# Rotation products in one row, one PSUM bank per unit, two triangle tiles and a shifted solve in the within-chunk stage

### Which function is being tuned?

```python
qr = _l2norm(_rotary(q, cos, sin)) * scale      # q, k: 8 heads x 64; one rotation per head and mode
kr = _l2norm(_rotary(k, cos, sin))
g = jnp.log(jnp.clip(tg * rho, 1e-06))
...
def step(S, inp):                               # over the 512 tokens
    q_t, k_t, v_t, b_g, b_beta = inp
    S = S * jnp.exp(b_g)[..., None, None]
    kv = jnp.einsum('mbhk,mbhkv->mbhv', k_t, S)
    dv = (v_t[None] - kv) * b_beta[..., None]
    S = S + k_t[..., :, None] * dv[..., None, :]
    o_t = jnp.einsum('mbhk,mbhkv->mbhv', q_t, S)
    return (S, o_t)
```

### What does the change do?

The parts get tiles of their own for keys and for queries, and VectorE makes all eight products of a quarter in one row. The two PSUM tiles of the projections are divided by unit and no longer by part; TensorE projects per unit, the queries behind the products of the quarter before, and SyncE loads x for the queries in each quarter. The second damping of a quarter moves behind the products of the next. There are two tiles `ea`; A is transposed inside the first quarter of the next group, ScalarE copies all eight banks, and the solve is shifted: its first rows come at the end of that quarter, its last eight rows in the first quarter of the group after. The turning of T follows five quarters behind. SyncE's order in a quarter is new, and the store of P comes a quarter later. Cut to its core:

```diff
-        part = [[sb(f"part{u}{x}", [P, GB, LO, C]) for x in range(2)] for u in range(2)]
+        part_k, part_q = ([[sb(f"{n}{u}{x}", [P, GB, LO, C]) for x in range(2)] for u in range(2)] for n in ("part_k", "part_q"))
...
-        p_x = [ps(f"p_x{x}", [P, 2, GB, C]) for x in range(2)]
+        p_x = [ps(f"p_x{u}", [P, 2, GB, C]) for u in range(2)]
...
+        SOLVE_FIRST = (range(23, 31), range(7, 10), range(13, 15), range(18, 23))
+        SOLVE_THEN = (range(1, 7), range(10, 13), range(15, 18), range(0))
+        OLD, NEW = 2, 1
...
-            def quarter(g, j, r, following, beyond, behind=None, last=False):
-                grp = g * NCH + j
+            def store_p(grp, r, n):
+                for u in range(2):
+                    wait(p_ready[u], n + 1)
+                sp.dma_start(s["od"][grp].rearrange("p (b x) -> p b x", b=GB)[:, :, bass.ds(r * (CQ * C), CQ * C)],
+                             p_form[:, :, :, :, :].rearrange("p b u i t -> p b (u i t)")).then_inc(p_stored, 16)
+            def quarter(grp, r, following, beyond, before, behind=None):
                 n = grp * QUARTERS + r
                 if following:
+                    wait(k_projected[1], n + 1)
+                    load_xk(*following[:2])
+                    wait(q_projected[1], n + 1)
+                    load_xq(*following[:2])
+                if beyond is not None:
                     for u in range(2):
-                        wait(d_done[u], n + 1)
-                        load_d(*following, u)
-                    wait(k_projected, n + 1)
-                    load_xk(*following[:2])
-                    if last:
-                        wait(q_projected, n + 1)
-                        load_xq(*following[:2])
-                if behind is not None:
-                    store_t(behind)
+                        wait(k_multiplied[u], n + 1)
+                        wait(q_multiplied[u], n + 1)
+                    load_tables(beyond, r, n + QUARTERS)
+                if following:
+                    wait(d_done[0], n + 1)
+                    load_d(*following, 0)
+                if before:
+                    store_p(*before, n - 1)
                 for u in range(2):
                     wait(k_placed[u], n + 1)
                     wait(q_summed[u], n + 1)
                     part_of = s["qd"][bass.ds(grp * GB, GB)].rearrange("b p x -> p b x")
                     sp.dma_start(part_of[:, :, bass.ds((r * 2 + u) * (LO * 2 * C), LO * 2 * C)],
                                  kq_t[u][:, :, :, :, :].rearrange("p b l x t -> p b (l x t)")).then_inc(kq_stored[u], 16)
-                if beyond is not None:
-                    for u in range(2):
-                        wait(k_multiplied[u], n + 1)
-                        wait(q_multiplied[u], n + 1)
-                    load_tables(beyond, r, n + QUARTERS)
-                for u in range(2):
-                    wait(p_ready[u], n + 1)
-                sp.dma_start(s["od"][grp].rearrange("p (b x) -> p b x", b=GB)[:, :, bass.ds(r * (CQ * C), CQ * C)],
-                             p_form[:, :, :, :, :].rearrange("p b u i t -> p b (u i t)")).then_inc(p_stored, 16)
+                if following:
+                    wait(d_done[1], n + 1)
+                    load_d(*following, 1)
+                if behind is not None:
+                    store_t(behind)
...
+                    last = pe.matmul(p_x[u][:, x, :, :].rearrange("p b t -> p (b t)"), now[:, x, u, :],
+                                     x_in[:, :, :].rearrange("p b t -> p (b t)"), start=True, stop=True)
+                last.then_inc(done[u], 1)
+            def project_k(n, u):
                 wait(xk_loaded, n * 16 + 16)
                 wait(k_weights, n + 1)
-                for u in range(2):
-                    wait(q_multiplied[u], n)
-                project(x_k, now_k, k_projected)
-            def project_q(n, grp):
-                wait(xq_loaded, grp * 16 + 16)
+                wait(q_multiplied[u], n)
+                project(x_k, now_k, u, k_projected)
+            def project_q(n, u):
+                wait(xq_loaded, n * 16 + 16)
                 wait(q_weights, n + 1)
-                for u in range(2):
-                    wait(k_multiplied[u], n + 1)
-                project(x_q, now_q, q_projected)
+                wait(k_multiplied[u], n + 1)
+                project(x_q, now_q, u, q_projected)
...
             def turn_a(grp):
+                for u in range(2):
+                    wait(a_ready[u], grp * QUARTERS + QUARTERS)
+                wait(g_copied, grp * 2 + 2)
                 for m in range(A_BANKS):
-                    if m == 0:
-                        for u in range(2):
-                            wait(a_ready[u], grp * QUARTERS + QUARTERS)
-                    wait(a_copied[m % 2], grp * (A_BANKS // 2) + m // 2)
+                    if m > 1:
+                        wait(a_copied, grp * A_BANKS + (m - 1))
...
-            def quarter(grp, r, chain, more=True):
+            def quarter(grp, r, turn=False, keep=True, more=True):
                 n = grp * QUARTERS + r
-                project_q(n, grp)
                 exponents(n, 0)
                 turn_keys(n, 0)
+                if turn:
+                    turn_a(grp - 1)
+                if more:
+                    project_k(n + 1, 0)
+                multiply(n, 0)
                 exponents(n, 1)
                 turn_keys(n, 1)
-                multiply(n, 0)
                 if more:
-                    project_k(n + 1)
+                    project_k(n + 1, 1)
                 multiply(n, 1)
-                if chain:
-                    turn_t(grp - 1, r)
-            def group(grp, chain, more=True):
-                with pe.Fori(0, QUARTERS if more else QUARTERS - 1) as r:
-                    quarter(grp, r, chain)
-                if not more:
-                    quarter(grp, QUARTERS - 1, chain, False)
-                if chain:
-                    wait(t_copied, grp * T_BANKS)
-                if not chain:
+                if keep:
                     wait(g_copied, grp * 2)
-                turn_a(grp)
-                for p in range(2):
-                    wait(a_copied[p], (grp + 1) * (A_BANKS // 2))
+                    turn_t(n - T_LAG, grp * A_BANKS)
+                if more:
+                    for u in range(2):
+                        project_q(n + 1, u)
...
+            with pe.Fori(2, GROUPS - 1) as grp:
+                quarter(grp, 0, turn=True)
+                with pe.Fori(1, QUARTERS) as r:
+                    quarter(grp, r)
+                scalars(grp, grp * QUARTERS - 1)
...
-            def copy_a(grp):
-                for m in range(0, A_BANKS, 2):
+            def copy_a(grp, p):
+                for m in range(A_BANKS):
                     act.wait_ge(a_turned, grp * A_BANKS + m + 1)
-                    act.activation(ea[:, 4 * m:4 * m + 4, :, :].rearrange("p t l s -> p (t l s)"),
-                                   p_c[0][:, :], ACT.Copy).then_inc(a_copied[0], 1)
-            def keep_t(grp, r):
+                    act.activation(ea[p][:, 4 * m:4 * m + 4, :, :].rearrange("p t l s -> p (t l s)"),
+                                   p_c[m % 2][:, :], ACT.Copy).then_inc(a_copied, 1)
...
+            def group(grp, p, old=True, new=True, more=True):
                 for r in range(QUARTERS):
                     n = grp * QUARTERS + r
+                    following = (r + 1) % QUARTERS
+                    place_keys(n, 0)
                     if r == 0:
                         act.wait_ge(g_stored, grp * 32)
-                    beyond = (r + 1) % QUARTERS
                     dampen(n, r, 0)
-                    if more or beyond:
-                        next_weights(n + 1, beyond, w_k, now_k, k_weights, k_projected)
-                    place_keys(n, 0)
+                    if more or following:
+                        next_weights(n + 1, following, w_k, now_k, k_weights, k_projected[1])
                     copy_keys(n, grp, r, 0)
+                    if r == 0 and new:
+                        copy_a(grp - NEW, p)
                     place_keys(n, 1)
+                    if more or following:
+                        next_weights(n + 1, following, w_q, now_q, q_weights, q_projected[1])
                     dampen(n, r, 1)
-                    if more or beyond:
-                        next_weights(n + 1, beyond, w_q, now_q, q_weights, q_projected)
                     copy_keys(n, grp, r, 1)
                     if r == 1:
                         small(grp)
-                    if chain:
-                        keep_t(grp - 1, r)
-                copy_a(grp)
+                    if r == 0 and old:
+                        keep_t(grp - OLD, QUARTERS - 1, 1 - p)
+                    if r > 0 and new:
+                        keep_t(grp - NEW, r - 1, p)
                 copy_scalars(grp)
...
+            def rotate(u, h, part, table, done):
```

(177 more changed lines are left out.)

24 lines of the change are left out of this document (14 added, 10 removed).

### Where does the old version spend its time?

How to read it: one execution, slowest core, us unless ns; L and a number is a source line. 1 busy time by engine, 2 the same in 40 slices (tenths; PEclk the granted TensorE clock), 3 DMA queues, 4 the chain that set the end, 5 groups by cost and what they waited for, 6 DMA issues and landing times. The chain is left out here.

```text
span 8096.5 us, 393944 instructions
## 1 busy us (share of the span) xinstructions
PE 5578.3 (69%) x157557; PEld 4062.9 (50%) x157557; DVE 6413.4 (79%) x8206; ACT 2150.2 (27%) x4383; POOL 3369.8 (42%) x1969
## 2 busy tenths in 40 slices
PE   6756666666666666666666588888888888874770
PEld 3334444444444444444444477777777777753440
DVE  6639999999999999999999677777777777756323
ACT  4533333333333333233333111111111111122220
POOL 4223333333333333333333355555555555522446
PEclk9866667666666666666666799999999999998795
DMA  2364556465555555555555477777777777752010
GB/s 75 120 225 144 157 161 177 145 174 161 158 161 163 154 172 149 169 170 152 171 156 154 145 229 227 230 227 229 227 229 227 229 227 229 228 156 75 10 45 25
DMA packets 1426278, 1348.90 MB, mean 167 GB/s; under 512 B 383716, under 2 KB 1160576, under 8 KB 1422128
## 3 DMA queue, kind: packets, MB, share of 16 engines
q1 hardware_dynamic: 1238832, 1184.02, 49.6%
q10 hardware_dynamic: 179200, 161.51, 6.2%
q0 software_dynamic: 8192, 2.75, 0.2%
HBM read 723.74 MB, written 638.19 MB: 168 GB/s over the span
## 5 line engine op out<-in xcount | busy, mean ns | idle before, releaser
L948 POOL TENSOR_TENSOR wc_k_sum<-wc_part 128x1024 f32<-128x1024 f32 x256 | 668.5, 2633 | 1961.7 <-DVE wc_part L970 1961.7
L1353 POOL TENSOR_TENSOR ac_state<-ac_state,ac_decay 128x1024 f32<-128x1024 f32 x512 | 989.3, 1932 | 805.0 <-PE ac_p_h L1219 805.0
L1023 DVE TENSOR_TENSOR wc_ea<-wc_ea,wc_s_tmp 128x120 f32<-128x120 f32 (+14 forms) x960 | 1257.6, 1310 | 33.1
L954 POOL TENSOR_TENSOR wc_kq_t<-wc_part 128x1024 f32<-128x1024 f32 x256 | 683.2, 2690 | 798.9 <-DVE wc_part L970 787.8
L1219 PE MATMUL ac_p_h<-ac_state,ac_kq_in 64*64 64x64 f32 x32768 | 728.9, 227 | 391.5 <-DVE ac_rest L1380 302.7
L1375 DVE TENSOR_TENSOR ac_p_h<-ac_p_h,ac_g_in 128x512 f32<-128x512 f32 x1024 | 716.2, 699 | 243.5 <-PE ac_p_h L1219 191.1
L1019 DVE TENSOR_TENSOR wc_s_tmp<-wc_ea 128x120 f32<-128x120 f32 (+14 forms) x960 | 863.1, 899 | 24.5 <-DVE wc_ea L1010 0.2
L1219 PEld LDWEIGHTS ac_p_h<-ac_state,ac_kq_in 64*64 64x64 f32 x32768 | 616.4, 137 | 503.3 <-issue 502.9
L1315 ACT ACTIVATE ac_u<-ac_p_u 128x256 f32<-128x256 f32 x1024 | 392.4, 383 | 1779.2 <-PE ac_p_u L1236 1573.5
L1380 DVE TENSOR_TENSOR ac_rest<-ac_p_h,ac_v_in 128x512 f32<-128x512 f32 x1024 | 707.9, 691 | 155.1 <-PE ac_p_o L1264 128.7
L740 PE MATMUL wc_p_t<-wc_ident,wc_k_sum 128*128 128x128 f32 x2048 | 515.5, 400 | 423.7 <-ACT wc_k_nat L842 423.7
(11 more groups left out here) (242 smaller groups left out, 8481.1 us busy)
## 6 DMA issues: line engine op xcount, KB each, us to landing
qd<-wc_kq_t SPq DMA_DIRECT2D x256, 1024.0 KB, 9.8
ac_kq_in<-qd SPq DMA_DIRECT2D x1024, 256.0 KB, 3.9
kd<-wc_k_nat ACTq DMA_DIRECT2D x128, 1024.0 KB, 11.4
ac_k_in<-kd SPq DMA_DIRECT2D x256, 512.0 KB, 4.2
od<-wc_p_form SPq DMA_DIRECT2D x128, 512.0 KB, 4.4
td<-wc_t_form SPq DMA_DIRECT2D x128, 512.0 KB, 9.2
ac_t_in<-td SPq DMA_DIRECT2D x1024, 64.0 KB, 3.3
ac_p_in<-od SPq DMA_DIRECT2D x256, 256.0 KB
```

The costliest lines, as they stand in the source:

```text
L948: po.tensor_tensor(flat(k_sum[u]), flat(part[u][0]), flat(part[u][1]), ALU.add).then_inc(k_summed[u], 1)
L954: po.tensor_tensor(kq_t[u][:, :, :, 1, :].rearrange("p h l t -> p (h l) t"), flat(part[u][0]), flat(part[u][1]), ALU.add).then_inc(q_summe ...
L1023: own.did(ve.tensor_tensor(rest, rest, step, ALU.subtract))
L1353: po.tensor_tensor(part, part, decay[p][:, heads, :].rearrange("p h l -> p l h").unsqueeze(3) .broadcast_to([P, LO, 2 * HQ, DK]), ALU.mult ...
```

### What were the times without the change?

| what | value |
|---|---|
| time, median of 3 | 8102.38 us |
| profiled execution, its own time | 8098.28 us |
| its span | 8096.5 us |
| busy over the span: TensorE matmul, VectorE, ScalarE, GpSimd | 69%, 79%, 27%, 42% |
| one group, 2600.00 to 2723.60 us: TensorE, VectorE, ScalarE, GpSimd busy | 77.55, 115.19, 39.69, 42.42 us of 123.60 |
| in that group: granted clock of TensorE, share of DMA engines, GB/s | 0.68, 0.56, 162 |
| the next stage, 5050 to 8090 us: VectorE busy, granted clock | 2062.25 us of 3040, 0.91 |

### What was predicted before the run?

VectorE was taken to pace the within-chunk stage. Savings of 6.1 + 3.3 + 9.1 = 18.5 us a group, less about 5, gave 420 us over 31 groups; less 8, 8102 - 412 = 7690 us, range 7580 to 7870.

### What happened to the run time?

Faster: a run takes 6.2% less time than it did.

The changed kernel takes 7598.02 us, the median of four runs (7596.46 to 7600.81), against 8101.79 us (8100.75 to 8102.4) beside it: a ratio of 0.9379, 95% interval 0.9362 to 0.9395. It is 504 us faster.

The account below looks back on a forecast made before the run.

Parts of the forecast that it names:

- The stalls: VectorE's solve operations held up by GpSimd's additions in the within-chunk stage: from 15.5 to 6.4 us a group, saving 9.1.
- The copies of A with their waiting: VectorE's four copies of A a group, 0.69 us each, and their waits go to ScalarE: 6.1 us a group saved.
- The wait for the products: VectorE's wait ahead of the damping, covered by the first solve of a quarter: 3.3 us a group saved.
- The 5 us given back: About 5 us a group lost to the late store of P before dampings and query projections close behind the last products.
- the last group's solve: At the stage's end, eight rows of the previous group come ahead of this solve: about 8 us added.
- The way to the other side: SyncE's order or TensorE's stream stretches a quarter from 30.9 to over 31 us; 8180 us at 31.5; slower: chance 0.05.

### Why was the prediction right, and where it missed?

The forecast was 7690 us with a range of 7580 to 7870; the kernel takes 7598. Direction and main terms held. It came 504 us down where 412 were forecast. The gains were larger than the sum had them, and a wait that it did not have took part of the surplus away. That the time lies inside the range owes something to luck: with that one wait removed the kernel takes 7505 us, below the range.

**The main cause.** The change takes about 15.6 us off each group of VectorE's stream, 124.3 to 108.7 us, and most of that is stall beside GpSimd: the same solve operations are busy 2120.8 us before and 1801.9 after. It is worth that much only because the same change moves the products of TensorE, the copies of A and the stores out of VectorE's way. The kernel before with GpSimd's additions cut to an eighth of their columns (the rest of the rotated keys and queries left out) loses 461 us of stall but only 151 us of time, since VectorE then waits 332.9 us for TensorE's products A and P where it waited 106.1, and 79.5 for the projections where it waited 7.0. And the changed kernel with a piece of the solve put back between the two sets of products takes 8060 us, 462 more, of which 226 are left when the additions are short. So about half of what the unbroken row brings is stall and half is order: who waits for the store of P and for the products. The granted clock of TensorE moved with the order (0.68 before, 0.75 after, 0.65 with the piece put back, from 1000 to 3900 us), and its share in these waits was not separated.

**The stalls, said to shrink by 9.1 us a group.** They shrank by 318.9 us over 31 groups, 10.3. The reading was right that a subtract of 3.18 us where 1.16 is free is VectorE held up by GpSimd, and that one tail of an addition per quarter would be left; it was said to be 1.6 us and is 1.36. GpSimd itself is also faster, 2.36 us an addition in place of 2.70. The sum took the stalls as free gain, though, and the short additions show that in the kernel before alone they are not.

**The copies of A with their waiting, 6.1 us a group.** The copies themselves were 128 of 0.69 us, 88 us, and the waiting in front of them 111.7 us; together 6.4 us for each of 31 groups, and all but 0.7 us of the waiting is gone. Put back alone they cost 259 us, 8.4 us a group, because the transposes and the quarter's first products then come later too: VectorE waits 116.9 us for the first and 45 us more for the second. That ScalarE had room for them held: it waits, and nothing waits for it on VectorE but those 0.7 us.

**The wait for the products, 3.3 us a group.** From 600 us on it fell from 106.1 to 10.8 us, 3.1 a group. The second group's first quarter, earlier, waits 13.0 us more, which makes it 2.7. The forecast had the first solve of a quarter cover this wait; which part of the change does it was not taken apart, but with a piece of that solve put between the products the wait is back at 87.3 us.

**The 5 us given back: the step that failed in kind.** The forecast gave back 5 us a group for two things, without splitting them: the store of P holding up the first damping in the two middle quarters, and the query projections coming close behind the last products around the start of a group. The first costs 30.4 us in all, 1 us a group. The second, if the 21.5 us ahead of the queries' products are it, costs 0.7. Both were foreseen and together put too high. What was not foreseen is the largest: 63.6 us in which VectorE stands at the jump back of its own loop, 4.6 us in every second group. The two triangle tiles made the loop's body two groups long, and with the loop written out the wait is gone and the kernel takes 7505.3 us. The packets on one of the queues that load instructions are 32 before, 107 after and 67 with the loop written out. The Trainium skill, page "Runtime: NRT & Kernel Launch", section "Instruction fetch mechanics", has instruction memory in pages of 256 instructions, two of them for most engines, and a fetch ahead of execution when a taken branch's target lies outside them. Counted in the built program, the loop's body grew from 213 instructions to 421, so by that rule the target of the longer loop's jump can lie outside the two pages; the traces agree: no such wait before, 4.6 us in 14 places after.

**What the sum left out.** It counted 31 groups and no first group. That one has no solve, and VectorE mostly waits in it for TensorE's query projections and products A and P. It took 117.1 us and takes 75.9, 41 us less; VectorE's waits in it fell from 69.9 to 29.9 us. GpSimd's sums were not what bound it: with the additions cut to an eighth in the kernel before it still takes 116.8 us. The forecast also put 8 us on the last group's solve; from its last damping to the next stage it takes 94.6 us before and 93.8 after. Against it, what follows the stage takes 15.6 us longer after the change (3567.5 for 3551.9 us); in the first 100 us of the next stage the granted clock is 0.74 after and 0.86 before, and VectorE gets through 98 operations in place of 108. Why the rest of it is longer was not tested.

**Sum of the rows.** Solve 318.9, copies 88, waits for transposes 111, for products 95, for projections 7, and 5 in front of the triangle's diagonal, less 30.4 for the store and 85.1 for loop and projections: 510 us over the stage. VectorE's time from the second group to the next stage fell by 468.8 us. Of the 41 us between the two, 16 are waits of the changed kernel in the second group's first quarter, ahead of the 600 us from which the waits are taken. Another 19 are no time: VectorE's instructions overlap at their ends, so their lengths add up to 404 us less while the time that they cover is 385 us less. Some 6 are not placed.

**The way to the other side** was a quarter stretched over 31 us by SyncE's order or TensorE's stream. It did not come, but it is near. With a piece of the solve ahead of the queries' products, SyncE waits four times as long for these (476.5 us from 1000 to 3000 us where it waits 116.1), and the store of P, queued behind the tables that need them, alone held VectorE for 190.8 us. The kernel was back at 8060 us.

### What carries over to other kernels?

When an operation takes much longer in one place than its shape does elsewhere, look at what the other engine on the same memory runs at that moment, and put work that reads PSUM beside it; but ask what will be waited for once the stall is gone, for it may hide another engine's chain: here, in the kernel before, 299 of 461 us came back as other waits. A stall and the order that causes it should be changed together, stores included. And when two buffers make a loop's body twice as long, look for a wait at its jump: here writing the loop out gained another 85 to 93 us, of which 63.6 are the wait itself.

### What did the runs show of the hardware?

- VectorE and GpSimd exclude each other by whole instructions, in some operations only. With GpSimd adding, VectorE's subtract of two SBUF operands (960 elements) took 3.18 us against 1.16, while its products of a PSUM operand with a table stayed at 4.60 to 4.62 us for four, with GpSimd adding or not. The hold goes both ways: before, a multiply slipped in between two additions and the pair took 5.45 us; after, with only products from PSUM beside them, 4.67 us. The Trainium skill, page "SBUF — State Buffer", section "SBUF: two separate sides", says that VectorE operations with two SBUF inputs and GpSimd operations that read SBUF take one pair of ports as an exclusive lock for the whole instruction; the traces agree.
- GpSimd's addition of 1024 elements per partition took 2.36 us with only products from PSUM beside it, and one of 128 elements 0.46 us. With the solve beside them they took 2.70 (2.63 for the keys) and 0.73 us.
- The jump back of VectorE's loop cost 4.6 us in each of 14 places once the body was two groups long (421 instructions in the built program); with a body of one group (213) no wait showed.
